# Expert tile 11, query projections and first row maxima: another order of the work between combining and attention

## What was changed

The last tile's `down` writes bank 7 instead of bank 5, so it no longer waits for VectorE's reading of tile 10, and some combinings of batch 2 are moved before and behind it. The projection of query pair 0 moves from behind batch 3 to before it, that of pair 1 from behind batch 5 to just behind it and with a bank of its own (0 instead of 4), that of pair 2 to behind the fifth row-maximum product. The first eight `smax` alternate with three combinings each of batches 6 and 7, in other banks (4 and 6). VectorE's list is put in the order that goes with it. The loads of WA and WB, which the last layer uses, move behind the query loads.

```diff
@@ -313,13 +313,19 @@
         RISE = 4
         EARLY = LEAD - RISE // 2
         NMAX = B * NH // 2
-        QBANK = (6, 4, 0)
+        QBANK = (6, 0, 0)
         SHB = (4, 2, 4, 2, 2, 2)
         SHFREE = (0, 0, 1, 2, 4, 5)
         NJ = 16
 
         def logit_bank(c):
             return PS[:, 6 if c else 7, 256:256 + HB * E1]
+
+        def y_bank(k):
+            return 7 if k == KT0 - 1 else 5
+
+        def smax_bank(M):
+            return 4 if M % 2 == 0 else 6 if M < UN else 2
 
         def weight_bank(u):
             return (2 if u < E1 else 6) + u % 2
@@ -395,8 +401,6 @@
                     load_down(4 * g + NPAIR + n)
 
             sp.wait_ge(y_pe, KT0)
-            sp.dma_start(WA, wa.rearrange("e (k p) r -> p e k r", p=P)).then_inc(ld_ab, 16)
-            sp.dma_start(WB, wb.rearrange("e p n -> p e n")).then_inc(ld_ab, 16)
             def stack(b, which):
                 for r in range(3):
                     rows = slice(3 * HD * r, 3 * HD * r + 3 * HD)
@@ -443,6 +447,7 @@
             stack(2, "q")
             qout(2)
             stack(3, "q")
+            sp.dma_start(WA, wa.rearrange("e (k p) r -> p e k r", p=P)).then_inc(ld_ab, 16)
             for b in range(B):
                 if b + 1 < B:
                     maxrow(b + 1)
@@ -453,6 +458,8 @@
                     stack(b + NPLACE, "q")
                 if b == 0:
                     qout(QC - 1)
+                if b == 1:
+                    sp.dma_start(WB, wb.rearrange("e p n -> p e n")).then_inc(ld_ab, 16)
 
             for g in range(QC):
                 sp.wait_ge(o_ok, g + 1)
@@ -1099,11 +1106,11 @@
             def down(k):
                 g, t = divmod(k, 3)
                 pe.wait_ge(at_ok, k + 1)
-                if k >= 1:
+                if 1 <= k < KT0 - 1:
                     pe.wait_ge(y_ok, k)
                 def product(e, f, lhsT, first, final):
                     jj = e % 4
-                    return pe.matmul(PS[32 * jj:32 * jj + 32, 5, 0:L], lhsT[:, 32 * jj:32 * jj + 32],
+                    return pe.matmul(PS[32 * jj:32 * jj + 32, y_bank(k), 0:L], lhsT[:, 32 * jj:32 * jj + 32],
                                      downw(e // 2)[:, e % 2, f, :], start=first, stop=final, skip_group_check=True)
                 if t < 2:
                     for n in (4 * g + 2 * t, 4 * g + 2 * t + 1):
@@ -1149,6 +1156,8 @@
                     shared(4 + k)
                 if k >= 1:
                     down(k - 1)
+                if k == KT0 - 1:
+                    first_pair([k - 2])
                 at_turn(k)
                 if k == 4:
                     pe.wait_ge(sh_act, 6)
@@ -1163,16 +1172,20 @@
                     first_pair(range(3))
                 if k == 7:
                     first_pair(range(3, 6))
-                if k >= 8:
+                if 8 <= k < KT0 - 1:
                     first_pair([k - 2])
+            for k in range(2):
+                combine(k, 2)
+            down(KT0 - 1)
             first_pair([KT0 - 2])
-            down(KT0 - 1)
+            for k in range(2, 6):
+                combine(k, 2)
             def smax(M):
 
                 b, g = divmod(M, UN)
-                if M == 0:
-                    pe.wait_ge(qp_free, 2)
                 if M == 1:
+                    pe.wait_ge(qp_free, 1)
+                if M == UN + 1:
                     pe.wait_ge(mo_x, QC)
                 if g == 0:
                     pe.wait_ge(st_in[b % NPLACE], 16 * 6 * (b // NPLACE + 1) + 16)
@@ -1182,7 +1195,7 @@
                     for m in range(LB):
                         for j in range(4):
                             q0 = m * P + 32 * j
-                            last = pe.matmul(PS[32 * j:32 * j + 32, 4 - 2 * (M % 2) + hh, m * L:m * L + L],
+                            last = pe.matmul(PS[32 * j:32 * j + 32, smax_bank(M) + hh, m * L:m * L + L],
                                              QST[b % NPLACE][0:NT, 2 * g + hh, q0:q0 + 32],
                                              KST[b % NPLACE][0:NT, 2 * g + hh, :], start=True, stop=True)
                 last.then_inc(s_pe, 1)
@@ -1202,21 +1215,30 @@
             early = list(range(EARLY))
             pe.wait_ge(th_ok, KT0)
             first_pair([KT0 - 1]).then_inc(mo_pe, 1)
-            for b in range(2, B):
+            for k in range(6, KT0):
+                combine(k, 2)
+            pe.wait_ge(ln_ok, LN3 + 1)
+            rope_mm(0, 2, XN, qp_pe, None, QBANK[0])
+            for b in range(3, B - 2):
                 for k in range(KT0):
                     last = combine(k, b)
                 if b % 2 == 1:
                     last.then_inc(mo_pe, 1)
-                if b in (3, 5):
-                    pe.wait_ge(ln_ok, LN3 + b // 2)
-                    rope_mm(b // 2 - 1, 2, XN, qp_pe, None, QBANK[b // 2 - 1])
+            pe.wait_ge(ln_ok, LN3 + 2)
+            pe.wait_ge(mo_x, 2)
+            rope_mm(1, 2, XN, qp_pe, None, QBANK[1])
+            for M in range(UN):
+                smax(early.pop(0))
+                for k in range(3 * M, 3 * M + 3):
+                    last = combine(k % KT0, B - 2 + k // KT0)
+                if M == 4:
+                    pe.wait_ge(ln_ok, LN3 + QC - 1)
+                    rope_mm(2, 2, XN, qp_pe, qp_free, QBANK[2])
+            last.then_inc(mo_pe, 1)
+            smax(early.pop(0))
+            maxturn(0)
             while early:
                 smax(early.pop(0))
-                if early and early[0] == 2:
-                    pe.wait_ge(ln_ok, LN3 + QC - 1)
-                    rope_mm(QC - 2, 2, XN, qp_pe, None, QBANK[QC - 2])
-                if early and early[0] == UN + 1:
-                    maxturn(0)
 
 
 
@@ -1635,7 +1657,7 @@
                 dve.wait_ge(ws_ok, k + 1)
                 if k >= 1:
                     dve.wait_ge(y_ok, k)
-                yp, y = PS[:, 5, 0:L], yparts(k)
+                yp, y = PS[:, y_bank(k), 0:L], yparts(k)
                 done(dve.tensor_scalar(y[:, 0, :], yp, WS[:, k:k + 1], None, ALU.mult))
                 done(dve.scalar_tensor_tensor(out=YR[:, :], in0=yp, scalar=WS[:, k:k + 1], in1=y[:, 0, :],
                                               op0=ALU.mult, op1=ALU.subtract))
@@ -1665,7 +1687,7 @@
             dve.wait_ge(rows_out, 16)
             def rowmax(M):
                 dve.wait_ge(s_pe, M + 1)
-                bk = 4 - 2 * (M % 2)
+                bk = smax_bank(M)
                 dve.tensor_reduce(MX[:, 2 * (M % UN):2 * (M % UN) + 2, :].rearrange("p h m -> p (h m)"),
                                   PS[:, bk:bk + 2, :].rearrange("p a n -> p (a n)")
                                   .rearrange("p (m n) -> p m n", n=L), AX, ALU.max).then_inc(s_max, 1)
@@ -1701,24 +1723,33 @@
 
             moved(0)
             apply(range(0, 2))
-            for g in range(1, QC - 1):
-                steps = qrope(g - 1)
-                moved(g)
-                steps.pop(0)()
-                steps.pop(0)()
-                apply(range(2 * g, 2 * g + 2))
-                for step in steps:
-                    step()
-            steps = qrope(QC - 2)
+            first, second, third = (qrope(c) for c in range(QC - 1))
+            first.pop(0)()
+            first.pop(0)()
+            moved(1)
+            first.pop(0)()
+            apply(range(2, 4))
+            first.pop(0)()
+            moved(2)
+            second.pop(0)()
+            second.pop(0)()
+            apply(range(4, 6))
+            rowmax(0)
+            second.pop(0)()
+            rowmax(1)
+            second.pop(0)()
+            for M in range(2, 6):
+                rowmax(M)
+            third.pop(0)()
+            for M in range(6, UN):
+                rowmax(M)
+            maxparts(0)
             moved(QC - 1)
-            for M in range(EARLY):
+            maxcopy(0)
+            while third:
+                third.pop(0)()
+            for M in range(UN, EARLY):
                 rowmax(M)
-                if M == UN - 1:
-                    maxparts(0)
-                    steps.pop(0)()
-                    maxcopy(0)
-                    while steps:
-                        steps.pop(0)()
 
             def normal(b, m):
```

## The program it belongs to

```python
# B = 8 batches of 128 tokens (S) x 256 features (L); 16 heads of 8; 32 experts, 6 of them per token
x = x + tanh(g_xattn[0]) * conv_attention(ctx, ctx, layernorm(x))
# layer 0, mixture of experts
buf = zeros(E * C + 1, h).at[slot].set(x[tok_idx])          # C = 48 slots of each of E = 32 experts
g, u = split(einsum('ech,ehf->ecf', buf[:E * C].reshape(E, C, h), w_gate_up), 2)
yb = einsum('eci,eih->ech', silu(g) * u, w_down)
x = x + tanh(g_ffn[0]) * (einsum('tk,tkh->th', topk_w, yb[slot]) + shared_expert(x))   # "combining"
# layer 1, attention of the queries from x on keys and values from ctx
q = rope(Wq @ layernorm(x) + bq); k = rope(Wk @ ctx + bk); v = Wv @ ctx + bv
prob = softmax(q.T @ k / sqrt(8))                            # needs the maximum of each row of scores
x = x + tanh(g_xattn[1]) * (Wm @ (prob @ v) + bm)
x = x + tanh(g_ffn[1]) * low_rank_experts(layernorm(x))
```

## Where the time went without the edit

| | before |
|---|---|
| median of 3 runs | 447.45 us (447.26 to 450.12) |
| the profiled execution: its own time, its span | 448.99 us, 447.3 us |
| TensorE matmul busy | 389.3 us (87% of the span) |
| VectorE busy | 271.4 us (61%) |
| ScalarE, GpSimd busy | 162.7 us (36%), 118.7 us (27%) |
| mean granted TensorE clock, as a share of full speed | 0.922 |
| row maxima (L1669), 64 instructions | 77.2 us, 1219 ns each |
| products of the row maxima (L1185), 64 groups of 16 | 32.9 us |
| combining (L1126), 288 products | 33.1 us |

### One profiled run, no edit

How to read it: one execution, slowest core, us unless ns; L and a number is a source line. 1 busy time by engine, 2 the same in 40 slices (tenths; PEclk the granted TensorE clock), 3 DMA queues, 4 the chain that set the end, 5 groups by cost and what they waited for, 6 DMA issues and landing times.

```text
span 447.3 us, 10317 instructions
## 1 busy us (share of the span) xinstructions
PE 389.3 (87%) x4249; PEld 240.4 (54%) x4249; DVE 271.4 (61%) x575; ACT 162.7 (36%) x359; POOL 118.7 (27%) x225
## 2 busy tenths in 40 slices
PE   0588996589979999998996598999999899999896
PEld 0455563474433466546873356776676545555554
DVE  1585987638862943565569888888987613225212
ACT  1224333052324211120110357888787467121210
POOL 7855999250031211002310100221123021020000
PEclk9859999756989999999997589999999799999999
DMA  6799411120011699717867607443500000000001
GB/s 185 230 292 278 138 36 35 37 90 4 13 54 46 189 328 264 228 27 200 149 160 126 153 17 158 89 84 72 108 3 4 5 3 1 0 1 26 21 1 47
DMA packets 51154, 43.63 MB, mean 98 GB/s; under 512 B 5504, under 2 KB 49956, under 8 KB 51108
## 3 DMA queue, kind: packets, MB, share of 16 engines
q1 hardware_dynamic: 48700, 40.85, 35.2%
q0 software_dynamic: 640, 1.80, 1.3%
q10 hardware_dynamic: 1768, 0.33, 0.4%
HBM read 36.22 MB, written 6.45 MB: 95 GB/s over the span
## 4 chain that ended last, share of the span: by engine, by line
PE 65%; DVE 15%; POOL 8%; DMA 4%; issue 3%; ACT 3%; SPq 1%; DVEq 0%; POOLq 0%; ACTq 0%
PE PS L1126 7%; PE PS L1356 7%; PE PS L1235 6%; PE PS L1336 6%; PE PS L1250 5%; PE PS L1185 5%; PE PS L1075 4%; PE PS L1021 3%; DVE MX L1669 3%; PE PS L1106 3%; DMA X<-in_x_dram 3%; PE PS L1140 2%; POOL SA L552 2%; PE PS L1269 2%; POOL R L562 2%
## 5 line engine op out<-in xcount | busy, mean ns | idle before, releaser
L814 ACT ACTIVATE R<-PS 128x512 f32<-128x512 f32 x128 | 74.1, 601 | 32.4 <-PE PS L1235 30.1
L1669 DVE TENSOR_REDUCE MX<-PS 128x4 f32<-128x1024 f32 x64 | 77.2, 1219 | 11.5 <-PE PS L1185 11.0
L1235 PE MATMUL PS<-R 75*32 75x256 bf16 x768 | 40.0, 290 | 4.9 <-DMA R<-MR 4.9
L1250 PE MATMUL PS<-R 128*32 128x256 f32 x512 | 40.2, 390 | 1.0 <-ACT R L823 1.0
L527 POOL TENSOR_TENSOR RSB<-RSA,MH 128x2 f32<-128x2 f32 (+3 forms) x19 | 13.8, 728 | 88.2 <-DVE RSA L1448 50.3
L1185 PE MATMUL PS<-R 72*32 72x256 bf16 x768 | 32.9, 297 | 4.1 <-DVE MX L1669 3.8
L1805 DVE TENSOR_TENSOR R<-PS,R 128x512 f32<-128x512 f32 x16 | 11.0, 690 | 40.8 <-ACT R L861 40.8
L1126 PE MATMUL PS<-R 128*128 128x256 bf16 x288 | 33.1, 273 | 2.6 <-issue 2.0
L626 POOL TENSOR_TENSOR X<-X,R 128x256 f32<-128x256 f32 x8 | 5.8, 730 | 109.1 <-ACT R L836 109.1
L1356 PE MATMUL PS<-WG,R 128*128 128x256 f32 x128 | 31.4, 390 | 1.2 <-DVE R L1805 1.2
L1126 PEld LDWEIGHTS PS<-R 128*128 128x128 bf16 x288 | 28.0, 98 | 7.6 <-issue 3.6
(11 more groups left out here) (268 smaller groups left out, 721.2 us busy)
## 6 DMA issues: line engine op xcount, KB each, us to landing
R<-kparts_d SPq DMA_DIRECT2D x24, 192.0 KB
WG<-in_L_ffn_w_gate_up_dram SPq DMA_DIRECT2D x6, 704.0 KB, 9.5
R<-in_L_ffn_w_gate_up_dram SPq DMA_DIRECT2D x6, 704.0 KB, 12.8
R<-qparts_d SPq DMA_DIRECT2D x18, 192.0 KB
WD<-in_L_ffn_w_down_dram SPq DMA_DIRECT2D x6, 352.0 KB
R<-in_L_ffn_w_down_dram SPq DMA_DIRECT2D x6, 352.0 KB
R<-kpad_d SPq DMA_DIRECT2D x1, 2048.0 KB, 9.0
kparts_d<-SA SPq DMA_DIRECT2D x4, 384.0 KB, 2.8
```

Source lines behind the costliest of these rows:

```text
L814: act.activation(PX[:, G % 4, H % 2].rearrange("p m n -> p (m n)"), PS[:, H % 2, :], ACT.Exp, scale=sc).then_inc(p_ok, 1)
L1235: last = pe.matmul(PS[32 * j:32 * j + 32, H % 2, m * L:m * L + L], KST[b % NPLACE][0:SROWS, h, k0:k0 + 32], QST[b % NPLACE][0:SROWS, h, :] ...
L1250: last = pe.matmul(PS[32 * j:32 * j + 32, 6, 0:L], V32[:, b % 2, m, 4 * q + j, :], PX[:, (2 * Q + j // 2) % 4, j % 2, m, :], start=(m == 0 ...
L1669: dve.tensor_reduce(MX[:, 2 * (M % UN):2 * (M % UN) + 2, :].rearrange("p h m -> p (h m)"), PS[:, bk:bk + 2, :].rearrange("p a n -> p (a n) ...
```

## Measured

Change in run time: +4.4%.

| | before | after |
|---|---|---|
| median | 447.36 us (446.98 to 450.12, 4 runs) | 468.24 us (464.75 to 468.79, 4 runs) |
| ratio to before, 95% interval | | 1.0436 (1.0371 to 1.0502) |
| the profiled execution: its own time, its span | 448.99 us, 447.3 us | 468.79 us, 467.1 us |
| TensorE matmul busy | 389.3 us (87%) | 394.5 us (84%) |
| VectorE busy | 271.4 us | 271.4 us |

The kernel is 4.4% slower by that ratio, and 20.9 us by the medians. VectorE's work is the same to the tenth of a microsecond. TensorE does the same number of matmuls (4249) in 5.2 us more of busy time, at a lower mean clock; the rest of the 19.8 us by which the span grew is TensorE standing still.

What follows compares the result with a forecast made beforehand. The stage was taken to end with the first score, waiting for the row-maxima transfer behind late-freed key loads: 447.5 + 5.6 (later score) - 2.4 (maxima done ahead) + 1 (queueing), given as 451.5 us, range 446.5 to 459.

Steps and rivals of the forecast that it cites:

- the first score: End of this stage, waiting for the row-maxima transfer until 249.33 before the change: forecast near 255, 5.6 us later.
- 1 us more for queueing: Row-maxima transfer queueing behind the key loads: forecast to cost about 1 us back.
- credit of 2.4 us: Behind the first score: two row maxima are by then done ahead, taking 2.4 us off the total.
- The gain at the last tile: TensorE's 1.96 us wait for the last expert tile's parts removed; batch pair 0 done near 204.5 instead of 205.6.
- The idle time before the projection: TensorE, with only 2 us of combining left, idles some 4.3 us before query projection 0, waiting for normalized pair 0.
- batches 3 to 5 (11.9 us) then end near 224.5: TensorE's combining of batches 3 to 5 behind the early projection: 11.9 us, ending near 224.5.
- The first row-maximum product: On TensorE, needs the query loads, which start near 227.3; forecast near 231.5.
- The weave: Eight turns of product (0.5 us) with three combinings (1.0 us), plus a projection (1.7 us): combining ends near 245, not 232.8.
- half clock within the weave: Opposite case: TensorE at half clock within the woven stretch would give 459 us; no chance of its own given.
- The maxima's transfer: Row maxima to MR, behind the key loads in the queue: starts near 251.8, first score 3.2 us behind.

## Review

### Why the prediction was wrong in size

Forecast were 451.5 us, range 446.5 to 459; it is 468.2 us. The way the time goes was named: early projection of query pair 0 makes TensorE idle, the weave (batches 6 and 7 combined in turn with the first row-maximum products) frees the key loads of batches 2 and 3 late, and the row-maxima transfer, which stands behind them in SyncE's list, becomes the end of the stage. The step that failed is the sizing of that way behind the first idle time: the first score was forecast 5.6 us later and 1 us more for queueing, and it came 17.4 us later (266.73 instead of 249.33). A credit of 2.4 us behind it was also taken, and the stretch behind the first score grew by 2.4 us instead.

**The main cause.** Two moves of TensorE's work made the first score late: the early projection of pair 0, and the weave. With the projection of pair 0 put back behind batch 3 the kernel took 460.3 us, with batches 6 and 7 combined before the first row-maximum product 459.7 us, with both 451.0 us, against 468.2 us with neither undone and 447.4 us before the change. So undoing both brings back 17.2 of the 20.9 us by the medians; this is rough, as the four executions with both undone took 443.7 to 455.1 us. By the medians the single gains (8.0 and 8.5 us) add up. Up to the first score, one trace each, they do not: 8.3 and 11.2 us singly, 15.6 together.

**The gain at the last tile** was forecast as 1.1 us for pair 0. Its update starts at 204.21 instead of 205.83; 0.4 us of these 1.6 were there already ahead of the tile's last activation (197.03 against 197.44). Right.

**The idle time before the projection** was forecast as 4.3 us and is 4.46. Right. What failed is the step behind it, "batches 3 to 5 (11.9 us) then end near 224.5": it priced them at full clock. After the idle time the granted clock was 0.50 until about 216; the projection took 3.57 instead of 1.7 us, the 108 products 13.06 instead of some 12. With the wait filled with products of no use the clock stayed at 1.00, the projection was back at 1.8 us and the 108 products at 11.95, and the query parts' store started 18.1 instead of 21.0 us behind pair 0's update. The Trainium skill, "TensorE: Matmul & The Clock Gate", section "What's actually happening", says that the slow clock is the default and activity releases it; the trace agrees, 0.50 after the idle stretch and 1.00 when that was filled.

**The first row-maximum product** was forecast for 231.5 and came at 236.08: 2.4 us for the query parts (ready at 225.2, forecast 222.8), 0.6 us for their store (5.1 us until the loads' issue, forecast 4.5) and 1.6 us for the loads (5.8 us, forecast 4.2). The 4.2 us stood on no row: before the change, combining covered these loads, and nothing showed their length.

**The weave**, forecast as 13.5 us, took 16.8. Behind a wait of 7.21 us its first turn ran at half clock and took 3.0 us and the second 2.1; each later one took 1.64, not 1.5. The prediction had named half clock within the weave as a risk; it held for little more than the first turn. With the waits filled the weave took 14.9 us.

**The maxima's transfer** was forecast as 3.2 us plus 1 us for queueing and took 7.28. With it moved ahead of the key loads it took 3.18 us, and the first score came 8.45 us sooner. So 4.35 us were the wait for the issue of the key loads (55.24 against 50.89 us behind pair 0's update) and 4.1 us the wait behind their data. The Trainium skill, "DMA: Bandwidth & Descriptors", section "Two DMAs through the same engine are not ordered", says that within one queue of one DMA engine the descriptors start in order; the traces are in line with that, as 24 KB took 7.28 us behind the key loads and 3.18 us ahead of them.

**The credit of 2.4 us** for two row maxima done ahead of the first score came only in part: from the first score to the next transfer of maxima it was 16.79 us instead of 17.63, 0.8 us less. Over the whole stretch from the first score to the end it was 200.37 us against 197.97. Three places took the time: 0.5 us between the second and the third transfer; 1.1 us between the fourth and the fifth (14.94 against 13.84), where the moved load of WB now stands just ahead; and 1.7 us in the last layer, whose second half took 33.68 us instead of 31.98 at a granted clock of 0.84 in one stretch. The place behind the WB load was longer than before in all five variants of the changed kernel too, by 0.3 to 4.2 us, but no run moved that load alone, so what the later loads cost stays open. The last layer's half took 33.5 us in two of the five variants and 31.98 to 31.99 in three, so this looks like a matter of the execution, which was not tested.

**The sum.** The forecast's own terms, 447.5 + 5.6 - 2.4 + 1, make 451.7 and not 451.5. Counted in spans, where before is 447.3, the forecast of 451.5 is 451.3: + 4.6 (first product), + 3.3 (weave), + 3.1 (transfer), + 4.8 (credit of 2.4 turned into a loss of 2.4) = 467.1; the profiled span is 467.1 us. These sizes are read from that same trace, so the agreement shows only that no large term is left out; the four executions took 464.75 to 468.79 us.

**What was not seen at all:** VectorE's new order puts rope steps between the row maxima, and the projection of pair 2 now stands behind the fifth row-maximum product. With both moves undone, the first product came 1.2 us sooner than before behind pair 0's update (25.67 against 26.85), but from it to the issue of the maxima it was 17.7 us instead of 13.5; in it VectorE waited 3.39 us for the product behind that projection, which ran at half clock (3.7 us instead of the 1.9 of before). So the first score was still 3.4 us later than before; this rest was read from one trace and not run by itself. The new order also finishes pair 1's rope behind two row maxima, and its parts' store stands ahead of the key loads in the same list: with the weave alone undone the key loads started 5.2 us behind the end of combining. There this did not hold the first score up, as the maxima's transfer was issued 0.1 us after the maxima were ready.

**Half clock is a part, not the whole.** Filling both waits brought 6.9 us at the first score but only 2.4 us in the median. Of the 6.9 us, 1.8 are a shorter time from the query parts' store to their loads, which the clock does not explain. Of the 19.0 us by which the first score is late (62.52 against 43.50 us behind pair 0's update), 12.1 stay with the waits filled and the clock at 1.00 from 204 to 248: they are the order of the work and the lengths of its transfers.

### What to carry to other kernels

A thing done sooner in an in-order engine helps only if its input is ready there: here a projection moved ahead of 4 us of ready work made the engine wait 4.46 us and then cost 1.9 us more at half clock. Before work is spread out ahead of a signal, look at what stands behind that signal in every in-order list: 21.7 us more to the key loads (48.66 us behind pair 0's update instead of 26.95) became 14.9 us more to the issue of the small transfer behind them. And where a short urgent transfer and large loads that only a later stage needs share a queue, the 6.5 us of room that the short one had in the profile is what may be spent.

### What the runs showed of the hardware

Three small transfers of 8 KB each (the row maxima) were ready 3.2 us after their issue with the queue empty and 6.3 to 7.3 us when key loads of 192 KB each were still under way; by the trace of the changed kernel one took 1.8 to 1.9 us from issue to landing as a rule and 5.5 us at most:

```profile
DMA to landing us min/median/max: 1.8/1.9/5.5
```

In the changed kernel TensorE's clock was 0.50 from about 209.5 to 216.3, most of it in full work behind a wait of 4.46 us. In the kernel before it fell without any long wait. Its stretches (columns as before):

```profile
236.00:238.00 2.00, 1.11 (x33) 0.76 (x32) 1.27 (x2) 0.00 (x0) 0.00 (x0) 1.00 0.84 153
238.00:240.00 2.00, 1.24 (x32) 0.67 (x32) 2.00 (x2) 0.00 (x0) 0.00 (x0) 1.00 0.93 140
240.00:242.00 2.00, 1.33 (x28) 0.78 (x32) 2.00 (x3) 0.00 (x0) 0.00 (x0) 0.66 0.92 128
242.00:244.00 2.00, 1.49 (x28) 0.54 (x16) 1.91 (x4) 0.00 (x0) 0.00 (x0) 0.50 0.78 113
```

There TensorE worked in pieces of 0.6 to 1.1 us with waits of at most 0.9 us for VectorE's row maxima between them, and the clock went from 1.00 to 0.50 within the third stretch. Products of no use in the waits of the changed kernel held it at 1.00, at no cost that shows up to the first score.
